# First weight loads regrouped by use, and seven TensorE fillers at the start instead of five

**Trace summary.** How to read it: one execution, slowest core, us unless ns; L and a number is a source line. 1 busy time by engine, 2 the same in 40 slices (tenths; PEclk the granted TensorE clock), 3 DMA queues, 4 the chain that set the end, 5 groups by cost and what they waited for, 6 DMA issues and landing times.

```text
span 96.1 us, 2005 instructions; the slowest of 8 cores (95.5 to 96.1 us)
## 1 busy us (share of the span) xinstructions
PE 85.9 (89%) x800; PEld 63.9 (66%) x800; DVE 55.3 (58%) x144; ACT 32.6 (34%) x80; POOL 13.0 (14%) x37
## 2 busy tenths in 40 slices
PE   5599998989849999999999999999996999979860
PEld 2288747858727759869679949986782798425330
DVE  0483376623574191227549687267536996687970
ACT  5120185403280050999030411403006485305000
POOL 3486035030000006000000000000000640000000
PEclk9999999999999999999999999999999999999995
DMA  1999999899999999999999997100000000000001
GB/s 56 155 335 283 319 337 320 275 362 329 335 335 332 334 340 312 350 360 290 358 361 329 355 334 249 61 0 0 0 0 0 7 0 0 0 0 0 0 0 55
DMA packets 3608, 18.90 MB, mean 197 GB/s; under 512 B 528, under 2 KB 784, under 8 KB 2320
## 3 DMA queue, kind: packets, MB, share of 16 engines
q1 hardware_dynamic: 3600, 18.79, 60.1%
HBM read 18.65 MB, written 0.13 MB: 195 GB/s over the span
## 4 chain that ended last, share of the span: by engine, by line
PE 71%; DVE 15%; ACT 5%; issue 3%; DMA 3%; DVEq 0%; ACTq 0%
PE ps L303 42%; PE ps L512 8%; PE ps L563 4%; PE ps L500 3%; DMA pack<-in_pack 3%; PE ps L355 2%; PE ps L309 2%; PE ps L490 2%; ACT vblk L611 2%; PE ps L371 1%; PE ps L381 1%; PE ps L330 1%; PE ps L444 1%; DVE xmod L839 1%; PE ps L587 1%
## 5 line engine op out<-in xcount | busy, mean ns | idle before, releaser
L309 PE MATMUL ps<-warm 128*128 128x512 bf16 x54 | 15.0, 412 | 1.1 <-POOL warm L247 1.1
L303 PE MATMUL ps<-xmT,w_qkv_g 128*128 128x128 f32 x128 | 15.2, 277 | 0.0
L303 PEld LDWEIGHTS ps<-xmT,w_qkv_g 128*128 128x128 f32 x128 | 14.7, 192 | 0.6 <-ACT xmT L658 0.5
L309 PEld LDWEIGHTS ps<-warm 128*128 128x128 bf16 x54 | 5.5, 103 | 6.2 <-POOL warm L247 1.1
L512 PE MATMUL ps<-w_out,aT 128*128 128x256 f32 x32 | 7.8, 388 | 0.2 <-DVE aT L893 0.2
L303 PE MATMUL ps<-w_qkv_g,xmT 128*128 128x512 f32 x16 | 7.6, 599 | 0.0
L674 ACT ACTIVATE kh<-ps,pack 128x128 f32<-128x128 f32 x16 | 4.6, 369 | 8.0 <-PE ps L303 8.0
L855 DVE TENSOR_TENSOR qh<-ps,pack 128x512 f32<-128x512 f32 x4 | 2.8, 692 | 7.7 <-PE ps L303 5.3
L512 PEld LDWEIGHTS ps<-w_out,aT 128*128 128x128 f32 x32 | 5.8, 190 | 1.5 <-issue 0.8
L303 PE MATMUL ps<-ada_w,cond_rep 128*128 128x256 f32 x24 | 6.2, 388 | 0.0
L292 POOL TENSOR_TENSOR xc<-mod,rows 128x256 f32<-128x256 f32 x1 | 1.4, 1366 | 33.4 <-DVE mod L805 33.4
(11 more groups left out here) (172 smaller groups left out, 143.8 us busy)
## 6 DMA issues: line engine op xcount, KB each, us to landing
w_qkv_g<-in_w_qkv SPq DMA_DIRECT2D x4, 1536.0 KB, 31.0
w_out<-in_w_out SPq DMA_DIRECT2D x2, 1024.0 KB, 33.9
w_ff<-in_w_ff SPq DMA_DIRECT2D x2, 1024.0 KB, 40.2
ada_w<-in_ada_w SPq DMA_DIRECT2D x3, 512.0 KB, 15.1
wgu<-in_w_gate_up SPq DMA_DIRECT2D x1, 1408.0 KB, 24.0
rows<-in_rows SPq DMA_DIRECT2D x1, 1280.0 KB, 14.4
w_qkv<-in_w_qkv SPq DMA_DIRECT2D x2, 384.0 KB, 6.4
w_qkv<-in_w_qkv SPq DMA_DIRECT2D x1, 768.0 KB, 9.1
```

Source lines behind the costliest of these rows:

```text
L303: last = mm(dst, w, m, start=(k == 0), stop=(k == len(pairs) - 1))
L309: mm(ps[:, b, :], warm[:, :], warm[:, :].unsqueeze(1).broadcast_to([P, 4, P]), start=True, stop=True)
```

**Starting point.**

| | us |
|---|---|
| device time, median of 3 runs (lowest, highest) | 98.54 (98.41, 98.76) |
| the profiled execution's own time | 97.86 |
| its span on the slowest core, 7 (all cores 95.5 to 96.1) | 96.1 |
| TensorE matmuls busy | 85.9 |
| the first five fillers on core 7, from 1.07 on | 2.31 |
| VectorE, ScalarE, GpSimd busy | 55.3, 32.6, 13.0 |

**Task.**

```
def cond_ref(x, emb):                       # 16 heads of 16
    scale, shift = split(emb @ W_emb + b_emb)
    xn = rms_norm(x, g_norm) * (1 + scale) + shift
    q, k, v = split_heads(xn @ W_qkv)
    q, k = rms_norm(q, g_q), rms_norm(k, g_k)
    o = softmax(q k^T / 4) v                # per sequence of 32 tokens
    return o + o @ W_out
def attn_ref(x):  ...  # causal attention, 16 heads of 16, w_qkv and w_out with biases
def cond2_ref(x, c): ...  # modulated attention of 16 heads of 128, then a GELU feed-forward of 1024
def ffn_ref(x):   ...  # quantised gated feed-forward of 704
x = x + attn_ref(cond_ref(x, cond))
x = x + ffn_ref(cond2_ref(x, cond))
```

**Change tried.** The two halves of `w_emb` become one load of 512 KB, 4 KB to a partition (they were two of 256 KB, 2 KB to a partition). `w_qkv1`, two loads of 384 KB by input half, becomes the keys' weights (256 KB) and then those of queries and values (512 KB). Layer 2's 768 KB become the same two parts, with the keys' behind `w1_fold` and the others behind `w1_apply`; `w1_fold` thus stands ahead of all of layer 2's weights. TensorE waits once for `w_emb`, once for the keys' weights and once for the queries' and values' of each layer. The first row of fillers has seven instead of five. The arithmetic is the same.

```diff
--- before.py
+++ after.py
@@ -61,7 +61,7 @@
 
 SHAPES = {
     "pack1": (P, N1), "pack3": (P, N3), "rows": (P, NR),
-    "w_emb": (2, P, KD, D), "w_qkv1": (KD, P, 3 * D), "w1_fold": (P, KD, D), "w1_apply": (P, KD, D), "w_qkv2": (P, KD, 3 * D), "w_out2": (P, KD, D),
+    "w_emb": (P, 2, KD, D), "w_k1": (P, KD, D), "w_qv1": (P, 2, KD, D), "w1_fold": (P, KD, D), "w1_apply": (P, KD, D), "w_k2": (P, KD, D), "w_qv2": (P, 2, KD, D), "w_out2": (P, KD, D),
     "ada_w": (NA, P, KD, ADA), "w_gate_up": (P, KD, 2 * F), "w_down": (P, KB, D),
     "w_qkv": (NG, P, KD, 3, HG * DH), "w_out": (2, P, H // 2, D), "w_ff1": (P, KD, FF), "w_ff2": (P, KF, D),
 }
@@ -92,7 +92,7 @@
         even, odd, b_qk2, b_v2 = (part(pack1, AT1, n) for n in ("even", "odd", "b_qk2", "b_v2"))
         ada_b, b_out, out_b, ffn_b2, norm_w = (part(rows, ATR, n) for n in ("ada_b", "b_out", "out_b", "ffn_b2", "norm_w"))
         qkv_b, ffn_b1 = (part(pack3, AT3, n) for n in ("qkv_b", "ffn_b1"))
-        w_emb, w_qkv1, w_qkv2 = sb("w_emb", [P, 2, KD, D]), sb("w_qkv1", [P, KD, 3 * D]), sb("w_qkv2", [P, KD, 3 * D])
+        w_emb, w_qkv1, w_qkv2 = sb("w_emb", [P, 2, KD, D]), sb("w_qkv1", [P, 3, KD, D]), sb("w_qkv2", [P, 3, KD, D])
         w1_fold, w1_apply = sb("w1_fold", [P, KD, D]), sb("w1_apply", [P, KD, D])
         w_out2, cond_rep, ada_w = sb("w_out2", [P, KD, D]), sb("cond_rep", [P, KD, N]), sb("ada_w", [P, NA, KD, ADA])
         wgu, wdn = sb("wgu", [P, KD, 2 * F]), sb("wdn", [P, KB, D])
@@ -131,8 +131,10 @@
         hsc, hpr, hpT = sb("hsc", [P, HG, T]), sb("hpr", [P, HG, T]), sb("hpT", [P, HG, N])
         hm, hi = sb("hm", [P, HG]), sb("hi", [P, HG])
 
-        w_fold = w_qkv1
-        hT = w_qkv1[:, :, :].rearrange("p k n -> p (k n)")[:, 0:KF * N].rearrange("p (k n) -> p k n", k=KF)
+        K1, Q1, V1 = range(3)
+        w_fold = w_qkv1[:, K1, :, :]
+        qkv1_room = w_qkv1[:, :, :, :].rearrange("p c k n -> p (c k n)")
+        hT = qkv1_room[:, 0:KF * N].rearrange("p (k n) -> p k n", k=KF)
         xc = sb("xc", [P, D])
         emb_room = w_emb[:, :, :, :].rearrange("p c k n -> p (c k n)")
         z, squares, res, y_gated = (emb_room[:, j * D:(j + 1) * D] for j in range(4))
@@ -144,10 +146,9 @@
         wguq = quant_room[:, 0:KD * 2 * F].rearrange("p (k n) -> p k n", k=KD)
         wdnq = quant_room[:, KD * 2 * F:KD * 2 * F + KB * D].rearrange("p (k n) -> p k n", k=KB)
         wsum, wstat = sb("wsum", [P, 3]), sb("wstat", [P, 6])
-        qkv1_room = w_qkv1[:, :, :].rearrange("p k n -> p (k n)")
         sizes_room = [qkv1_room.bitcast(BF16)[:, 0:2 * F], qkv1_room.bitcast(BF16)[:, 2 * F:4 * F],
                       emb_room.bitcast(BF16)[:, 0:KB * D].rearrange("p (k n) -> p k n", k=KB)]
-        qkv2_room = w_qkv2[:, :, :].rearrange("p k n -> p (k n)")
+        qkv2_room = w_qkv2[:, :, :, :].rearrange("p c k n -> p (c k n)")
         rg, hid = qkv2_room[:, 0:F], qkv2_room[:, F:2 * F]
         quant_used = KD * 2 * F + KB * D
         hq = quant_room[:, quant_used:quant_used + KB * P]
@@ -202,13 +203,13 @@
 
         loads = [
             ("in_pack1", pack1[:, :], a["pack1"]),
-            ("in_w_scale", w_emb[:, 0, :, :], a["w_emb"][0]),
-            ("in_w_shift", w_emb[:, 1, :, :], a["w_emb"][1]),
-            ("in_w_qkv1_k0", w_qkv1[:, 0, :], a["w_qkv1"][0]),
-            ("in_w_qkv1_k1", w_qkv1[:, 1, :], a["w_qkv1"][1]),
-            ("in_w_qkv2", w_qkv2[:, :, :], a["w_qkv2"]),
+            ("in_w_emb", w_emb[:, :, :, :], a["w_emb"]),
+            ("in_w_k1", w_qkv1[:, K1, :, :], a["w_k1"]),
+            ("in_w_qv1", w_qkv1[:, Q1:V1 + 1, :, :], a["w_qv1"]),
             ("in_w1_fold", w1_fold[:, :, :], a["w1_fold"]),
+            ("in_w_k2", w_qkv2[:, K1, :, :], a["w_k2"]),
             ("in_w1_apply", w1_apply[:, :, :], a["w1_apply"]),
+            ("in_w_qv2", w_qkv2[:, Q1:V1 + 1, :, :], a["w_qv2"]),
             ("in_ada0", ada_w[:, 0, :, :], a["ada_w"][0]),
             ("in_rows", rows[:, :], a["rows"]),
             ("in_w_out2", w_out2[:, :, :], a["w_out2"]),
@@ -309,28 +310,29 @@
                     mm(ps[:, b, :], warm[:, :], warm[:, :].unsqueeze(1).broadcast_to([P, 4, P]), start=True, stop=True)
 
             pe.wait_ge(sem("warm_set"), 1)
-            keep_warm(5, 7)
+            keep_warm(7, 7)
 
             pe.wait_ge(sem("ones_set"), 1)
             pe.wait_ge(sem("xsq_made"), 1)
             accumulate(ss_ps, [(ones[:, :], xsq[:, k, :]) for k in range(KD)]).then_inc(sem("ss_made"), 1)
             keep_warm(2, 7)
             pe.wait_ge(sem("cond_spread"), 1)
-            for c, name in enumerate(("in_w_scale", "in_w_shift")):
-                loaded(pe, name)
+            loaded(pe, "in_w_emb")
+            for c in range(2):
                 for m in range(KD):
                     last = accumulate(mod_ps[c][:, m, :], [(w_emb[:, c, k, m * P:(m + 1) * P], cond_rep[:, k, :]) for k in range(KD)])
                 last.then_inc(sem("mod1_made"), 1)
 
 
             keep_warm(2, 7)
+            loaded(pe, "in_w_k1")
             for k in range(KD):
-                loaded(pe, f"in_w_qkv1_k{k}")
                 pe.wait_ge(sem("xn_made"), k + 1)
-                last = mm(k_ps, xn[:, k, :], w_qkv1[:, k, K_COLS], start=(k == 0), stop=(k == KD - 1))
+                last = mm(k_ps, xn[:, k, :], w_qkv1[:, K1, k, :], start=(k == 0), stop=(k == KD - 1))
             last.then_inc(sem("qk_made"), 1)
-            accumulate(q_ps, [(xn[:, k, :], w_qkv1[:, k, Q_COLS]) for k in range(KD)]).then_inc(sem("qk_made"), 1)
-            accumulate(v_ps[0], [(xn[:, k, :], w_qkv1[:, k, V_COLS]) for k in range(KD)]).then_inc(sem("v_made1"), 1)
+            loaded(pe, "in_w_qv1")
+            accumulate(q_ps, [(xn[:, k, :], w_qkv1[:, Q1, k, :]) for k in range(KD)]).then_inc(sem("qk_made"), 1)
+            accumulate(v_ps[0], [(xn[:, k, :], w_qkv1[:, V1, k, :]) for k in range(KD)]).then_inc(sem("v_made1"), 1)
 
             def ada(c, part):
 
@@ -341,7 +343,7 @@
 
             def fold(rr):
 
-                accumulate(bank(FOLD_BANKS[rr], cols=D), [(w1_fold[:, k, rr * P:(rr + 1) * P], w_qkv2[:, k, K_COLS]) for k in range(KD)]
+                accumulate(bank(FOLD_BANKS[rr], cols=D), [(w1_fold[:, k, rr * P:(rr + 1) * P], w_qkv2[:, K1, k, :]) for k in range(KD)]
                            ).then_inc(sem("fold_made"), 1)
 
             def scores(l):
@@ -395,7 +397,7 @@
             pe.wait_ge(sem("kT_kept1"), 2)
             scores(1)
 
-            loaded(pe, "in_w_qkv2")
+            loaded(pe, "in_w_k2")
             pe.wait_ge(sem("w1_fold_made"), KD)
             for rr in range(KD):
                 fold(rr)
@@ -418,16 +420,17 @@
             last.then_inc(sem("o2T_made"), 1)
             for m in range(KD):
                 last = accumulate(k2T_ps[:, m, :],
-                                  [(w_fold[:, r, (KD + m) * P:(KD + m + 1) * P], oT[:, r, :]) for r in range(KD)])
+                                  [(w_fold[:, r, m * P:(m + 1) * P], oT[:, r, :]) for r in range(KD)])
             last.then_inc(sem("k2T_made"), 1)
+            loaded(pe, "in_w_qv2")
             pe.wait_ge(sem("o2T_kept"), 1)
             for m in range(KD):
-                accumulate(q2T_ps[m], [(w_qkv2[:, k, m * P:(m + 1) * P], o2T[:, k, :]) for k in range(KD)]
+                accumulate(q2T_ps[m], [(w_qkv2[:, Q1, k, m * P:(m + 1) * P], o2T[:, k, :]) for k in range(KD)]
                            ).then_inc(sem("q2T_made"), 1)
             pe.wait_ge(sem("qT_kept2"), 1)
             pe.wait_ge(sem("kT_kept2"), 2)
             scores(2)
-            accumulate(v_ps[1], [(o2T[:, k, :], w_qkv2[:, k, V_COLS]) for k in range(KD)]).then_inc(sem("v_made2"), 1)
+            accumulate(v_ps[1], [(o2T[:, k, :], w_qkv2[:, V1, k, :]) for k in range(KD)]).then_inc(sem("v_made2"), 1)
             ada(0, 1).then_inc(sem("mod_made0"), 1)
             head_out(2)
             ada(2, 0).then_inc(sem("mod_made_scale2"), 1)
@@ -632,7 +635,7 @@
 
             def keep_fold(rr):
                 act.wait_ge(sem("fold_made"), rr + 1)
-                f(w_fold[:, rr, K_COLS], bank(FOLD_BANKS[rr], cols=D), ACT.Copy).then_inc(sem("fold_kept"), 1)
+                f(w_fold[:, rr, :], bank(FOLD_BANKS[rr], cols=D), ACT.Copy).then_inc(sem("fold_kept"), 1)
 
             for j in range(2):
                 exponentials(1, j, 1.0)
@@ -1045,15 +1048,18 @@
 
     order = small_heads(np.arange(D)[:, None])[:, :, 0].T.reshape(-1)
     w1 = i["L0_cond_W_out"][order][:, order]
+    w_qkv1 = i["L0_cond_W_qkv"].reshape(KD, P, 3, D).transpose(1, 0, 2, 3)
     parity = (np.arange(P) // HD % 2).astype(np.float32)
     w2 = i["L0_attn_w_qkv"].T
+    w_qkv2 = small_heads(w2).reshape(P, KD, 3, D)
     b2 = i["L0_attn_b_qkv"]
     w_down = np.concatenate([i["L0_ffn_w_down"].T, np.zeros((KB * P - F, D), np.float32)])
     shared = {
         "rows": np.tile(np.concatenate([i["L0_cond2_ada_b"], i["L0_attn_b_out"], i["L0_cond2_out_b"], i["L0_cond2_ffn_b2"],
```

(5 more changed lines are left out.)

**Estimate beforehand.** Until 11 us two waits bound the kernel: late squares with slow modulation (core 7) and layer 1's second weight half (core 5). Removing both starts queries 0.9 to 1.3 us earlier: 98.5 - 1.2 = 97.3 us, range 96.8 to 98.1.

**Outcome.** Slower: a run takes 0.98% more time than it did.

The changed kernel takes 99.77 us (median of 4 runs, 99.22 to 99.84) against 98.49 us (98.41 to 98.76) before on the same chip. The comparison puts the ratio at 1.0098, 95% interval 1.0057 to 1.014, so about 1.0% slower; the ratios in this document are of that kind and not quotients of the medians, which would give 1.013 here. Medians and ranges are of all runs; the ratios leave out executions in which one half of the chip ran slower at a lower clock, as some do of the kernel before too, or that took over 1.5% more than the fastest of their kernel. The forecast was 97.3 us. The profiled execution took 99.72 us with a span of 97.9 us on its slowest core, 5; before it was 96.1 us on core 7.

A forecast was written before the change was run, and what follows sets the result against it.

The forecast's parts named there:

- the one on the first load: Start-up, modulation: 16 matmuls at core 5's pace (2.35 us) or better; the sum has no wait for merged `w_emb`.
- strongest counter-case: Start-up: single load lands whole at 6.3 us or later, clock stays low, xn 0.4 us later: 98.9 us; slower 0.06.
- The fillers: Before the modulation: seven reach about 4.2 us, close most of core 7's 0.99 us gap; 0.9 us or more back.
- The keys' weights first: Layer 1 projections: keys' 256 KB land near 7.2 us, before xn at about 8.3, removing core 5's wait until 9.97.
- Queries' and values' weights at 9.5 us: Layer 1 loads: same end byte count, one issue earlier, 9.5 instead of 9.9 us; queries start at about 9.6.
- Nothing behind takes it back: After queries start: the work is a chain, so the 0.9 to 1.3 us won there stays won.

**Why the prediction was wrong.**

The forecast was a gain of 1.2 us, to 97.3 us, with 0.84 on faster; measured was a loss of 1.0%.

**Main cause.** The kernel is slower because the two loads of `w_emb` became one. With that one load put into the kernel before and nothing else changed, the kernel took 100.05 us, a ratio of 1.0126 (1.0058 to 1.0194); with the two loads put back into the changed kernel, the ratio was 0.9974 (0.9914 to 1.0035). Before, the scale half landed 3 to 4 us after its issue and its eight matmuls ran while the shift half was on its way; only one core of eight waited for it at all, for 0.3 us. The shift half was there at 5.7 to 6.7 us. With one load nothing of the modulation can start before all has landed. After the change that was at 5.9 to 7.7 us (4.7 to 6.5 us from an issue at 1.2), and seven of eight cores waited 0.8 to 1.9 us. So the single load, issued 0.4 us earlier than the shift half had been, was there later than that half on most cores.

**The wait costs twice.** The wait itself is one part, the pace of the 16 matmuls behind it the other. On the slowest core of the changed kernel TensorE idled 1.84 us for `w_emb`, and then the 16 matmuls took 3.63 us at a granted clock of 0.57 in the stretch from 8 to 12 us, that is mostly at the 1.2 GHz level; its two fillers just before the wait had gone at the faster pace. On another core with the same landing (7.86 us) they took 2.02 us. The difference, 1.6 us, is that of the spans, 97.9 and 96.3 us. The loss is not always a fall of the clock: with the single load put into the kernel before, TensorE was still at its slow starting pace when it had to wait, and the modulation then took 3.75 us on five cores and 3.44 us on the slowest, though they waited 1.4 us or less; with the two loads it had taken 2.18 to 3.62 us. When nine fillers instead of two kept TensorE of the changed kernel busy for most of the wait, the modulation took 2.02 us at most on every core, the slowest span was 96.4 us and the time 98.34 us, a ratio of 0.9986 (0.9937 to 1.0036): that took back what was lost, although the data still came at up to 7.3 us. The Trainium skill, "TensorE: Matmul & The Clock Gate", section "What's actually happening", names these two levels, 2.4 GHz for a busy array and 1.2 GHz for an idle one. The trace agrees: at the slow pace two more fillers add 0.86 us (3.17 us for seven, 2.31 us for five), 0.43 us each, and at the fast one seven more add 1.52 us (2.11 us for nine, 0.59 us for two), 0.22 us each. A 128x128 float32 matmul record lasts 421 ns and 275 ns.

**The forecast's step that failed** was the one on the first load. Its sum has no term for a wait on the merged `w_emb`: it takes the modulation to start as soon as TensorE is ready for it. Measured, TensorE was ready at about 5.1 to 6.1 us and the load was there at 5.9 to 7.7 us, a wait of 0.8 to 1.9 us on seven cores, and on the slowest core the modulation took 3.63 us behind it, where 2.35 us or less was forecast. The forecast named this as its strongest counter-case (one load landing at 6.3 us or later, the clock staying low, 98.9 us) but gave slower only 0.06. Yet the kernel before already showed that the second half could be as late as 6.7 us and that cores differ by 1 us. The counter-case was also too small: it put the late load and the low clock together at 0.4 us, and came out 0.9 us short of the measured 99.77 us. What the forecast said of the rest held where the load came early: on three cores it was there by about 6.0 us, the modulation took 2.02 us, queries started at 9.58 to 9.68 us (forecast 9.6), and these cores ended at 94.6 to 94.9 us.

**The fillers: right in direction and roughly in size.** Seven instead of five were expected to close the gap ahead of the sum of squares and to bring the slowest core's modulation to 2.35 us or so. Alone they gave 97.65 against 98.15 us, ratio 0.995 (0.9926 to 0.9974), with modulations of 1.95 to 2.73 us. The 0.9 us forecast for the slowest core became 0.5 us of time, as the second half of `w_qkv1` then holds six cores until 9.2 to 10.1 us.

**The keys' weights first: right for a core, worth nothing in the time.** With the new order and cut of the loads behind `w_emb` alone (two loads of `w_emb`, five fillers) the ratio was 0.9999 (0.9961 to 1.0036). In the changed kernel the keys' weights were there at 6.7 to 8.4 us (7.2 was forecast), and no core waited for them. A core with a quick modulation started its queries at 9.19 us and ended at 94.4 us; one with a slow modulation started them at 10.93 and ended at 95.8 us. The metric is the slowest core.

**Queries' and values' weights at 9.5 us: too early.** With two loads of `w_emb` and seven fillers five cores waited for them until 9.9 to 10.6 us. In the changed kernel no core did, because everything ahead of them was late or they came at about 9 us. Whether the kernel with two loads and seven fillers is faster or slower than the kernel before with seven fillers stays open: 0.9974 with an interval of 0.9914 to 1.0035 on one chip and 0.995 on another can't be ranked.

**Nothing behind takes it back: right.** From the start of the queries to the end three cores of the changed kernel took 84.9 us each, with starts at 9.68, 11.35 and 12.98 us.

**Longer rows** are not needed for the loss: the single load read in rows of 2 KB also left the kernel slow, at 1.0073 (1.0007 to 1.0139). Nor did they bring a gain that could be seen.

What is not settled is why the merged load is there later than the second of two halves was, and why a load of 512 KB takes 4.7 us on one core and 6.5 us on another of the same execution. The semaphore of a load counts to 16, and the Trainium skill, "DMA: Bandwidth & Descriptors", section "Why a DMA increments its semaphore by 16 and not by 1", says that it stands for up to 16 DMA engines that finish independently, so that only the full count means that all has landed. No run here shows which engine came last.

**What to carry to other kernels.**

Don't merge two early loads when the first half has work of its own: the issue that is saved costs 0.42 us of a queue that nobody waits for, while the consumer loses the overlap and waits for the slowest core's last byte. Where TensorE must wait at the start, keep it busy up to the last moment, since the pace of the matmuls behind the wait can cost as much as the wait itself (1.6 us beside a wait of 1.84 us here). And judge a change in the start-up by the latest of the cores in each row, not by the core that is slowest now.

**What the runs showed of the hardware.**

- After two fillers at the faster pace (0.59 us for the two), waits of 1.84 to 2.04 us were followed by a modulation at the slow pace (3.29 to 3.63 us, granted clock 0.57 to 0.66 in 8:12 us) on all four cores that had them, one of the changed kernel and three with the single load in short rows. On the cores of these two executions that had waited 1.5 us or less it took 2.02 us, and 2.20 us on one that had not waited. One core of the changed kernel waited 1.91 us and then ran at 2.02 us with a clock of 1.00; its two fillers before the wait had taken 1.06 us, at the slow pace. Why it came out faster, no run shows.
- The granted clock of a stretch does not show the slow pace of the start. With the one load put into the kernel before, the 16 matmuls took 3.75 us on five cores while the clock of 8:12 us reads 1.00; the median record of 421 ns gives it away. So the duration of a known record is to be read beside the clock. The Trainium skill, "TensorE: Matmul & The Clock Gate", section "Wait — 56ns, not 53.3ns?", has matmuls of 512 columns start 426.7 ns apart on the slow clock. The trace agrees: seven fillers of 512 columns took 3.17 us at the start and five 2.31 us, 0.43 us for each further one.
- The same 140 KB load `pack1` landed 2.1 to 3.6 us after its issue by core in one execution of the changed kernel, where the sum of squares, which needs it, starts at 4.02 us on one core and at 5.04 us on the core where `pack1` was last.
